# The output projection of a transformer layer on eight cores: seven half-size products in place of eight

## The diff under test

The same projection is computed with one level of Strassen's scheme (Winograd's form). The contraction is taken 1,024 hidden values at a time, `u` = 0 to 15: the low 512 and the high 512. The tokens are split into a lower and an upper 1,024, the outputs into two halves of 512. With A11, A12 (lower tokens), A21, A22 (upper tokens) and the weights B11 to B22, the seven products of 512 x 128 x 512 columns are:

- P1 = A11 B11, P2 = A12 B21, P3 = S4 B22, P4 = A22 T4, P5 = S1 T1, P6 = S2 T2, P7 = S3 T3
- S1 = A21 + A22, S2 = S1 - A11, S3 = A11 - A21, S4 = A12 - S2
- T1 = B12 - B11, T2 = B22 - T1, T3 = B22 - B12, T4 = B21 - T2

Each product is 4 matmuls. P1 goes to bank 0 and is drained; P6 is added on top in PSUM and the sum goes to a new f32 accumulator `U`, which belongs to three of the four output quarters and is added to them once at the end. Banks 1 and 2 hold P5 then P5+P3, and P7 then P7+P4. For P2 ScalarE first copies the accumulator into bank 3, and copies it back after the product. So VectorE has six drains of 512 columns for each of 128 groups (`pi`) of seven products, ScalarE one in the form of two copies. The sums S are made by VectorE, the differences T by GpSimd (T2 and T4 of `u` = 0 by VectorE). A block `Bk` (0 to 63) is two groups: 256 lower and 256 upper tokens of one `u`.

```diff
--- before.py
+++ after.py
-NCK = 32
+NU = 16
+NB = 4 * NU
...
+    U = sb("U", [128, 8, 512], F32, 68096)
+    xl15 = sb("xl15", [128, 1024], BF16, 209408)
+    wlo = [sb("wlo0", [128, 4, 1024], BF16, 92672), sb("wlo1", [128, 4, 1024], BF16, 182784)]
+    whi = [sb("whi0", [128, 4, 1024], BF16, 141824), sb("whi1", [128, 4, 1024], BF16, 190976)]
+    def A11(i): return h[i][:, 0, :, 0, :]
+    def A21(i): return h[i][:, 0, :, 1, :]
+    def A12(i): return h[i][:, 1, :, 0, :]
+    def A22(i): return h[i][:, 1, :, 1, :]
+    S1 = A21
+    def B11(i): return wlo[i][:, :, 0:512]
+    def B12(i): return wlo[i][:, :, 512:1024]
+    def B21(i): return whi[i][:, :, 0:512]
+    def B22(i): return whi[i][:, :, 512:1024]
+    T3 = B12
...
+            if q == 11:
+                e.wait_ge(p_pv, 8)
+                g_load_wlo(e, 0)
             if q == 12:
                 e.wait_ge(p_smm, NT)
-                g_load_wc(e, 0)
-                g_load_wc(e, 1)
+                g_load_whi(e, 0)
             g_norm2(e, q)
-        for c in range(2, NCK):
-            e.wait_ge(p_cpz, (c - 2) * 16 + 16)
-            g_load_wc(e, c)
+            if q == 12:
+                g_T1(e, 0)
+            if q == 13:
+                g_T3(e, 0)
+        for Bk in range(NB - 4):
+            u, b = Bk // 4 + 1, Bk % 4
+            if b == 0:
+                if u == 1:
+                    e.wait_ge(p_pv, NT)
+                else:
+                    e.wait_ge(p_cpz, 56 * (u - 1))
+                g_load_wlo(e, u)
+                g_load_whi(e, u)
+            if b == 1:
+                e.wait_ge(v_s4, Bk + 2)
+                g_T1(e, u)
+                g_T3(e, u)
+            if b == 2:
+                e.wait_ge(v_s4, Bk + 2)
+                g_T2(e, u)
+                g_T4(e, u)
+        for tt in range(7):
+            pi = 8 * (NU - 1) + tt
+            e.wait_ge(v_cpe, 6 * pi + 6)
+            e.tensor_tensor(out=x_t[:, tt + 8, 0:512], in0=x_t[:, tt + 8, 0:512], in1=U[:, tt, :],
+                            op=ALU.add)
+            e.tensor_tensor(out=x_t[:, tt + 8, 512:1024], in0=x_t[:, tt + 8, 512:1024], in1=U[:, tt, :],
+                            op=ALU.add).then_inc(g_fin, 1)
+            e.tensor_tensor(out=x_t[:, tt, 512:1024], in0=x_t[:, tt, 512:1024], in1=U[:, tt, :],
+                            op=ALU.add).then_inc(g_fin, 1)
...
+    def g_diff(e, out, a, b):
+        for z in range(4):
+            i = e.tensor_tensor(out=out[:, z, :], in0=a[:, z, :], in1=b[:, z, :], op=ALU.subtract)
+        return i
+    def g_T1(e, u):
+        i = u % 2
+        e.wait_ge(d_wlo[i], 64 * (u // 2 + 1))
+        g_diff(e, T1[i], B12(i), B11(i)).then_inc(g_T, 1)
+    def g_T3(e, u):
+        i = u % 2
+        e.wait_ge(d_whi[i], 64 * (u // 2 + 1))
+        e.wait_ge(g_T, gT(u, 1))
+        g_diff(e, T3(i), B22(i), B12(i)).then_inc(g_T, 1)
...
+    def g_T2(e, u):
+        i = u % 2
+        g_diff(e, T2[i], B22(i), T1[i]).then_inc(g_T, 1)
+    def g_T4(e, u):
+        i = u % 2
+        e.wait_ge(g_T, gT(u, 3))
+        g_diff(e, T4[i], B21(i), T2[i]).then_inc(g_T, 1)
...
+        for Bk in range(NB):
+            i = (Bk // 4) % 2
+            for j in range(2):
+                t_p1(e, Bk, j)
+                if Bk == 0 and j == 0:
                     e.wait_ge(g_xl2, 15)
                     e.wait_ge(v_lnTe2, 14)
-                    t_transpose(e, 6, 2, p_lnT2)
-                if G == 0 and k == 3:
+                    t_transpose(e, 6, xl2(14), p_lnT2)
+                if 1 <= Bk < NB - 1 and j == 0:
+                    t_rails(e, 2 * Bk + 2, 4)
+                t_p5(e, Bk, j)
+                if Bk == 0 and j == 1:
+                    t_rails(e, 3, 4)
+                t_p7(e, Bk, j)
+                t_p6(e, Bk, j)
+                if Bk == 0 and j == 0:
+                    t_rails(e, 2, 4)
+                t_p3(e, Bk, j)
+                if Bk == 0 and j == 1:
                     e.wait_ge(g_xl2, 16)
-                    t_transpose(e, 7, 3, p_lnT2)
-
...
+    def t_product(e, bk, A, B, j, first):
+        for z in range(4):
+            i = e.matmul(bank(bk), A[:, z, j * 128:(j + 1) * 128], B[:, z, :],
+                         start=(first and z == 0), stop=(z == 3),
+                         skip_group_check=True)
         i.then_inc(p_cpz, 1)
+    def t_p1(e, Bk, j):
+        u, pi = Bk // 4, 2 * Bk + j
+        if pi >= 1:
+            e.wait_ge(v_cpe, 6 * pi - 2)
+        if j == 0:
+            e.wait_ge(a_gelu, 2 * Bk + 1 if Bk else 2)
+            e.wait_ge(d_wlo[u % 2], 64 * (u // 2 + 1))
+        t_product(e, 0, A11(Bk % 2), B11(u % 2), j, True)
+    def t_p5(e, Bk, j):
+        u, pi = Bk // 4, 2 * Bk + j
+        if pi >= 1:
+            e.wait_ge(v_cpe, 6 * pi - 1)
+        if j == 0:
+            e.wait_ge(v_s1, Bk + 1)
+            e.wait_ge(g_T, gT(u, 1))
+        t_product(e, 1, S1(Bk % 2), T1[u % 2], j, True)
+    def t_p7(e, Bk, j):
+        u, pi = Bk // 4, 2 * Bk + j
+        if pi >= 1:
+            e.wait_ge(v_cpe, 6 * pi)
+        if j == 0:
+            e.wait_ge(v_s3, Bk + 1)
+            e.wait_ge(g_T, gT(u, 2))
+        t_product(e, 2, S3[Bk % 2], T3(u % 2), j, True)
+    def t_p6(e, Bk, j):
+        u, pi = Bk // 4, 2 * Bk + j
+        e.wait_ge(v_cpe, 6 * pi + 1)
+        if j == 0:
+            e.wait_ge(v_s2, Bk + 1)
+            if u == 0:
+                e.wait_ge(v_T, 1)
+            else:
+                e.wait_ge(g_T, gT(u, 3))
+        t_product(e, 0, S2[Bk % 2], T2[u % 2], j, False)
+    def t_p3(e, Bk, j):
+        u, pi = Bk // 4, 2 * Bk + j
+        e.wait_ge(v_cpe, 6 * pi + 2)
+        if j == 0:
+            e.wait_ge(v_s4, Bk + 1)
+            e.wait_ge(d_whi[u % 2], 64 * (u // 2 + 1))
+        t_product(e, 1, S4[Bk % 2], B22(u % 2), j, False)
+    def t_p2(e, Bk, j):
+        u, pi = Bk // 4, 2 * Bk + j
+        e.wait_ge(a_pre, pi + 1)
+        if j == 0:
+            e.wait_ge(a_gelu, 2 * Bk + 2)
+        t_product(e, 3, A12(Bk % 2), B21(u % 2), j, False)
+    def t_p4(e, Bk, j):
+        u, pi = Bk // 4, 2 * Bk + j
+        e.wait_ge(v_cpe, 6 * pi + 3)
+        if j == 0:
+            if u == 0:
+                e.wait_ge(v_T, 2)
+            else:
+                e.wait_ge(g_T, gT(u, 4))
+        t_product(e, 2, A22(Bk % 2), T4[u % 2], j, False)
...
+            if q == NT:
+                v_T2(e)
+                v_T4(e)
             if q >= 2:
                 v_attend(e, q - 2)
             if q >= 4:
...
+            if q == NT:
+                v_S3(e, 0)
+                v_S1(e, 0)
+                v_S2(e, 0)
+                v_S4(e, 0)
+        for Bk in range(NB):
+            for j in range(2):
+                pi = 2 * Bk + j
+                tt = pi % 8
+                v_drain(e, pi, 1, 0, x_t[:, tt, 0:512])
+                if Bk == 0 and j == 0:
+                    v_norm2_out(e, 14, 6)
+                if 1 <= Bk < NB - 1 and j == 1:
+                    v_S1(e, Bk + 1)
+                v_drain(e, pi, 2, 1, x_t[:, tt + 8, 512:1024])
+                if 1 <= Bk < NB - 1 and j == 1:
+                    v_S2(e, Bk + 1)
+                if Bk == 0 and j == 1:
+                    v_S3(e, 1)
+                e.wait_ge(v_cpe, 6 * pi + 2)
+                v_drain(e, pi, 3, 2, x_t[:, tt + 8, 512:1024])
+                if 1 <= Bk < NB - 1 and j == 0:
+                    v_S3(e, Bk + 1)
+                if pi < 8:
+                    e.wait_ge(p_cpz, 7 * pi + 4)
+                    e.tensor_copy(out=U[:, tt, :], in_=bank(0)).then_inc(v_cpe, 1)
+                else:
+                    v_drain(e, pi, 4, 0, U[:, tt, :])
+                if 1 <= Bk < NB - 1 and j == 1:
+                    v_S4(e, Bk + 1)
+                if Bk == 0 and j == 1:
+                    v_S1(e, 1)
+                v_drain(e, pi, 5, 1, x_t[:, tt, 512:1024])
+                if Bk == 0 and j == 1:
+                    v_S2(e, 1)
+                if pi == 8 * NU - 1:
+                    e.wait_ge(v_cpe, 6 * pi + 5)
+                    e.tensor_tensor(out=x_t[:, tt, 512:1024], in0=x_t[:, tt, 512:1024], in1=U[:, tt, :],
+                                    op=ALU.add)
+                    e.tensor_tensor(out=x_t[:, tt + 8, 512:1024], in0=x_t[:, tt + 8, 512:1024],
+                                    in1=U[:, tt, :], op=ALU.add)
+                    e.tensor_tensor(out=x_t[:, tt + 8, 0:512], in0=x_t[:, tt + 8, 0:512],
+                                    in1=U[:, tt, :], op=ALU.add).then_inc(v_u, 1)
+                    e.wait_ge(v_u, 1)
+                v_drain(e, pi, 7, 2, x_t[:, tt + 8, 0:512])
+                if Bk == 0 and j == 1:
+                    v_norm2_out(e, 15, 4)
+                    v_S4(e, 1)
+    def v_drain(e, pi, n, bk, acc):
+        e.wait_ge(p_cpz, 7 * pi + n)
+        e.tensor_tensor(out=acc, in0=bank(bk), in1=acc, op=ALU.add).then_inc(v_cpe, 1)
+    def v_T2(e):
+        e.wait_ge(g_T, 1)
+        e.wait_ge(d_whi[0], 64)
```

(166 more changed lines are left out.)

## What the kernel has to compute

```python
x = x + _L0_attn_ref(_layernorm(x), L0_attn_W)
x = x + _L0_ffn_ref(_layernorm(x), rail_maker, rail_up_proj, w_cproj)

def _L0_ffn_ref(x, rail_maker, rail_up_proj, w_cproj):
    xr = x.reshape(b, t, 64, 16)
    y = jnp.einsum('btri,hrij->bthrj', xr, rail_maker)
    z = jnp.einsum('bthrj,hrkj->bthrk', y, rail_up_proj)
    h = jax.nn.gelu(z.reshape(b, t, -1), approximate=False)
    return h @ w_cproj.T                      # 16,384 -> 1,024
```

## Baseline

| what | value |
|---|---|
| time, median of 3 runs | 1228.43 us (1227.8 to 1252.81) |
| the profiled execution: time, span of its slowest core | 1227.16 us, 1225.6 us |
| spans of the 8 cores | 1223.0 to 1225.6 us |
| mean granted TensorE clock | 0.999 to 1.000 |
| busy: PE, DVE, ACT, POOL | 98%, 62%, 28%, 10% |
| chain that ended last: PE, of which line 370 (projection) | 95%, 73% |

### Its profile

The page is one execution under the profiler, slowest core; times in us unless marked ns, Lnnn a source line. Parts: engine busy times, 40 slices in busy tenths (PEclk is TensorE's granted clock), DMA queues, the critical chain, the costliest instruction groups (busy, mean ns, idle before and its releaser), DMA issues.

```text
span 1225.6 us, 16345 instructions; the slowest of 8 cores (1223.0 to 1225.6 us)
## 1 busy us (share of the span) xinstructions
PE 1197.7 (98%) x6136; PEld 534.4 (44%) x6136; DVE 758.2 (62%) x721; ACT 347.6 (28%) x372; POOL 117.3 (10%) x190
## 2 busy tenths in 40 slices
PE   5899999999999999999999999999999999999998
PEld 2444455544444444444444444444444444444443
DVE  3850455446666666666666666666666666666666
ACT  3434433442222222222222222222222222222221
POOL 5210011020000001000000000000000000000000
PEclk9999999999999999999999999999999999999999
DMA  9822000040222222333333222222222222222226
GB/s 188 225 36 34 1 1 1 1 70 1 35 35 35 36 35 36 41 41 41 37 41 43 35 35 35 36 35 35 36 35 35 35 35 35 35 35 35 35 35 274
DMA packets 25705, 57.67 MB, mean 47 GB/s; under 512 B 2848, under 2 KB 2848, under 8 KB 25376
## 3 DMA queue, kind: packets, MB, share of 16 engines
q0 software_dynamic: 21024, 39.86, 24.0%
q1 hardware_dynamic: 4608, 16.78, 4.0%
HBM read 88.08 MB, written 8.39 MB: 79 GB/s over the span
## 4 chain that ended last, share of the span: by engine, by line
PE 95%; DMA 2%; DVE 1%; issue 1%; ACT 0%; POOL 0%; DVEq 0%; ACTq 0%; SPq 0%; POOLq 0%
PE PS L370 73%; PE PS L337 5%; PE PS L297 5%; PE PS L282 5%; PE PS L357 3%; PE PS L271 3%; DMA wv_bf<-wvT 2%; PE PS L257 1%; DMA x_t<-x 1%; PE PS L327 1%; POOL wv_bf L151 0%; DVE x_t L409 0%; PE PS L312 0%; DVE x_t L456 0%; DVE bnst L421 0%
## 5 line engine op out<-in xcount | busy, mean ns | idle before, releaser
L409 DVE TENSOR_TENSOR x_t<-PS,x_t 128x1024 f32<-128x1024 f32 x512 | 627.1, 1225 | 310.2 <-PE PS L370 310.2
L370 PE MATMUL PS<-wbuf,h_a 128*128 128x512 bf16 x2048 | 455.9, 379 | 0.5 <-DVE x_t L409 0.5
L370 PE MATMUL PS<-wbuf,h_b 128*128 128x512 bf16 x2048 | 455.6, 379 | 0.0
L370 PEld LDWEIGHTS PS<-wbuf,h_b 128*128 128x128 bf16 x2048 | 195.0, 98 | 241.3 <-issue 42.4
L370 PEld LDWEIGHTS PS<-wbuf,h_a 128*128 128x128 bf16 x2048 | 194.7, 98 | 241.5 <-issue 42.2
L548 ACT ACTIVATE h_b<-PS 128x2048 bf16<-128x2048 f32 x64 | 120.1, 1877 | 349.6 <-PE PS L357 349.6
L548 ACT ACTIVATE h_a<-PS 128x2048 bf16<-128x2048 f32 x64 | 120.1, 1877 | 335.1 <-PE PS L357 335.1
L186 POOL DMA_DIRECT2D wbuf<-wcT x128 | 68.0, 545 | 822.6 <-PE PS L370 812.4
L297 PE MATMUL PS<-kf,xl_fm 128*128 128x512 bf16 (+3 forms) x320 | 61.4, 347 | 0.0
L271 PE MATMUL PS<-wv_bf,xl_fm 128*128 128x512 bf16 x256 | 59.1, 387 | 1.6 <-DVE vt L440 1.6
L456 DVE SCALAR_TENSOR_TENSOR x_t<-PS,rl,x_t 128x1024 f32<-128x1024 f32 x16 | 20.5, 1284 | 59.8 <-PE PS L337 59.8
(11 more groups left out here) (62 smaller groups left out, 358.5 us busy)
## 6 DMA issues: line engine op xcount, KB each, us to landing
wbuf<-wcT POOLq DMA_DIRECT2D x128, 256.0 KB, 7.4
x_t<-x SPq DMA_DIRECT2D x16, 512.0 KB, 16.1
y<-x_t SPq DMA_DIRECT2D x16, 512.0 KB, 2.6
wv_bf<-wvT POOLq DMA_DIRECT2D x8, 256.0 KB, 16.8
wk_bf<-wkT POOLq DMA_DIRECT2D x8, 256.0 KB, 29.5
abA<-abp POOLq DMA_DIRECT2D x1, 1024.0 KB, 8.6
abB<-abp POOLq DMA_DIRECT2D x1, 1024.0 KB, 14.4
```

The costliest lines, as they stand in the source:

```text
L370: i = e.matmul(bank(2 * (g % 2) + eh), h_sl[c % 2][:, zi, tt * 128:(tt + 1) * 128], wbuf[:, (c % 2) * 4 + zi, eh * 512:(eh + 1) * 512], st ...
L409: e.tensor_tensor(out=x_t[:, tt, :], in0=bank(bk, 2), in1=x_t[:, tt, :], op=ALU.add).then_inc(v_cpe, 1)
```

## On the chip

The edit saved 8.7% of the run time.

| | before | after |
|---|---|---|
| time, median | 1228.37 us (4 runs, 1227.8 to 1252.81) | 1122.2 us (4 runs, 1120.52 to 1123.46) |
| ratio, 95% interval | | 0.9135 (0.9121 to 0.9149) |
| profiled execution: time, spans of the 8 cores | 1227.16 us, 1223.0 to 1225.6 us | 1123.46 us, 1117.3 to 1121.5 us |
| PE busy, DVE busy, ACT busy, POOL busy | 98%, 62%, 28%, 10% | 96%, 71%, 43%, 39% |

What follows compares the result with a forecast made beforehand. TensorE was taken to bound the projection loop, with VectorE fitting beneath it. From 1228 us, 110 were taken off for fewer matmuls, then 13, 6 and 2 added for the second half, start and end: 1139 us, range 1118 to 1180.

Steps and rivals of the forecast that it cites:

- TensorE sets the time, and 512 matmuls fewer give 110 us: Projection loop: TensorE sets the pace; 3,584 matmuls in place of 4,096, at 0.215 us each, save 110 us if nothing replaces them.
- A block of fourteen products and two rail groups: Changed projection loop: TensorE's time for one block, 56 x 0.215 + 0.88 = 12.9 us.
- A drain of 512 columns takes 0.69 us, a bf16 sum of 1,024 elements 0.68: VectorE's added work: a drain about 0.69 us; four sums 2.7 us at a bf16 PSUM copy's 681 ns, 4.9 at drain price.
- VectorE needs 11 to 12 us of a block's 12.9: VectorE per block: twelve drains at 8.3 us, four sums and 0.1 us handoffs; most banks come free in time.
- 0.2 us a block, 13 us, for the tight second half and GpSimd's traffic: Second half of each block, three of four sums: about a microsecond of slack, which slower sums or GpSimd's traffic would consume.
- 6 us at the loop's start: Loop start: allowance for waiting on weights, two weight differences and four sums ahead of the last rows, 6 us.
- 2 us at the end: End of the loop: the three extra additions cost 2 us.
- One thing that the forecast took for granted: Projection loop: VectorE needs some 11 to 12 us of 12.9, so most banks come free in time.

## Looking back

### Why the prediction was right, and where its sizes were off

The forecast was 1139 us (1118 to 1180), faster; 1122.2 us were measured.

- **TensorE sets the time, and 512 matmuls fewer give 110 us.** Right, and the main cause of the 106 us gained. Putting an eighth product back into each group of the changed kernel, with all its drains, sums and differences kept, gave 1231.96 us (one run): 109.8 us for 512 matmuls. A block of fourteen products and two rail groups was forecast at 12.9 us and takes 12.95, against 14.68 for the same work before.
- **A drain of 512 columns takes 0.69 us, a bf16 sum of 1,024 elements 0.68.** Right: 687 ns, and 678 to 682 ns where GpSimd is idle. The Trainium skill ("VectorE: DVE Perf Modes", section "Rules for kernel authors") gives `tensor_tensor` on bf16 in SBUF a doubled rate. The trace agrees: 1,024 bf16 elements take as long as 512 f32 ones from PSUM.
- **VectorE needs 11 to 12 us of a block's 12.9.** Too high. Between 400 and 1000 us, 46 blocks, it idled 121.4 us, 2.6 us a block, so it needs 10.3. The step that failed was adding whole durations: operations back to back start 0.60 us apart, not 0.68. There was room even for the seventh drain: with P2 drained by VectorE in place of ScalarE's two copies the kernel took 1124.6 us. Moving that drain to ScalarE is worth about 2 us of the 106.
- **0.2 us a block, 13 us, for the tight second half and GpSimd's traffic.** The mechanism exists, the size was wrong: this is the term that was mis-sized most. Three blocks in four take 12.95 to 12.96 us and the fourth 13.00, which makes about 0.05 x 16 = 0.8 us, and the last blocks, where GpSimd adds `U` to the output and two sums of VectorE take 1.18 and 1.15 us, bring the loop's loss to about 1.5 us. That the slack is real but thin in the blocks with GpSimd's differences was shown from both sides: with one more 0.68 us sum a block the kernel took 1140.3 us, and with that sum and GpSimd's differences cut to 8 columns 1123.8 us.
- **6 us at the loop's start.** Far too high. On core 0 the first matmul of the loop came 0.8 us earlier than before (278.19 against 279.01 us): the weights' differences and the sums ran while TensorE was still multiplying probabilities and values, so they never met the path. In the first block TensorE then stood about 1.2 us longer than before; its longest wait there, 0.96 us up to 280.18, was for VectorE's copy into `xl_fm`. Together the start cost about 0.4 us.
- **2 us at the end.** Right: the last drain waits about 1.1 us for the three additions ahead of it and is 0.5 us shorter, and what follows it grew by 1.4 us, as the stores of two tiles now wait for the end; together 2.0 us.

The 17 us between forecast and result are these allowances: 13, 6 and 2 us were set aside beside the 110, and about 1.5, 0.4 and 2.0 were needed. The kernel before with one matmul in eight left out and each bank drained by itself, so with none of the scheme's sums, took 1118.3 us; the whole scheme costs 3.9 us above that.

One thing that the forecast took for granted is owed to the order of the drains. The same seven-eighths of the matmuls with the old drain of 1,024 columns took 1133.4 us. The drain of 1.22 us, which was hidden behind 1.72 us of matmuls, just misses 1.51 us of them. With each bank filled and drained by itself (512 columns) the same seven-eighths took 1118.3 us. In the changed kernel each bank is drained by itself too, two or three products lie between one use of a bank and the next, and that wait does not appear.

### What to carry to other kernels

When TensorE is the limit and the matmuls keep their shape, the matmuls saved are the gain; then check each bank's round trip (matmuls to drain to reuse) at the new, shorter pace, not at the old one, since a drain that was just hidden comes into view. For added work on another engine, take its idle time from a timeline with the overlap of neighbours in it, and look for a second engine that stretches it in some blocks only. Work of another engine placed at a seam between stages can be nearly free where the engine on the path is still busy, as at this loop's start, which cost 0.4 us.

### What the runs showed that was not expected

- A VectorE sum with both inputs in SBUF is stretched by a GpSimd operation that reads SBUF, from 0.68 us to as much as 1.67, while a drain, with one input in PSUM, stays at 0.67 to 0.69. With the GpSimd operations cut to 8 columns the means fell from 1109 and 922 ns to 681 and 682. The Trainium skill ("SBUF — State Buffer", section "Who interferes with whom") says that a VectorE instruction with two SBUF inputs contends with a GpSimd instruction that reads SBUF, and that one with at most one SBUF input, outside the modes that use both ports, does not. The runs agree.
- The sum is held and not slowed. In the changed kernel every stretched sum of the loop (66 on core 4) ended 0.55 us after the end of the GpSimd operation that ran when the sum started. The other way round, a GpSimd difference of 1.15 us took 1.42 where a sum was running at its start. So a sum's length depends on how much of a 1.15 us GpSimd operation is left when it begins. One extra sum in each block moved these meetings and raised the mean of the first sum (S3) from 739 to 1109 ns and that of S1 from 817 to 922.
- Two VectorE operations in a row, on different tiles, start 0.60 us apart while the profile gives each 0.68 us.
